# Running Wo two turns and FFN four turns behind the scores in a fused attention and FFN kernel on eight cores

## The chip, the cores and the metric

The kernel runs on the 8 cores of one Trainium2 chip. Each core computes 2 of the 16 batch elements (4,096 rows of 1,024) on its own; the cores exchange nothing. The metric is the device time of the slowest core in microseconds, the median of three runs.

## The reference

One post-norm layer in float32 on x of shape (16, 2048, 1024):

```
q = x @ Wq + bq                        16 heads of 64
k, v = x @ Wk + bk, x @ Wv + bv        2 key/value heads of 64, 8 query heads each
scores: each query against a window of 256 keys around it, no scaling; softmax
x1 = layernorm(x + attention @ Wo + bo)
W_real, W_imag: 512 x 512, each unfolded from two small factors G1, G2
out_real = x1_real @ W_real.T - x1_imag @ W_imag.T + bias_real
out_imag = x1_real @ W_imag.T + x1_imag @ W_real.T + bias_imag
y = layernorm(x1 + [out_real, out_imag])
```

## The kernel before

The 4,096 rows of a core are 32 tiles of 128 rows (NT), in groups of four. The program is written engine by engine: the order of each engine is spelled out, with semaphores between them. Matrices and activations are bfloat16 in SBUF, sums are float32 in PSUM.

A preamble builds the FFN weights (`gates`, 8 blocks: VectorE multiplies one factor into a mask, 8,192 columns in EX, and TensorE contracts it with the other factor), then projects K, V and Q of group 0.

After that comes one turn for each tile s. For tile s a turn holds three blocks of scores (`scores(s, k)`, 4 matmuls each). All three use the same four PSUM banks pS, so each waits for the exponential of the one before (`ex`, on ScalarE); two of the three are masked by VectorE (`masked`). For tile s-1 it holds the product of probabilities and values in two halves (`av`), which share banks 2 and 3, with reciprocal and scaling by VectorE (`norm`), a transpose by DMA (`attn_t`, on SyncE's queue), and the product with Wo in two halves of 8 matmuls (`wo`), to which VectorE adds the residual and of which it takes statistics (`o_residual`, `o_stats`). ScalarE makes the reciprocal standard deviation (`rstd`), VectorE normalises (`x1_norm`), and a DMA transposes again (`x1_t`). For tile s-3 a turn holds FFN in two halves of 8 matmuls (`ffn`), residual, statistics, `out_norm` and the store. In turns 0 to 27 TensorE also projects two eighths of Q and one tile of V for the next group, and in each fourth turn K. Turns 28 to 31 have no projections. A tail finishes tiles 29 to 31; there attention and x1 of the last tile are transposed by TensorE (`transposes`).

`wlist` is the table of all PSUM users in TensorE's order with their banks; the waits for a free bank (`take_w`) come from it. POOL adds the biases `bo` and `beta` and issues the loads of x, Wq and Wo, in a loop of its own. SyncE issues the x rows for the residual (`load_r`), transposes and stores in one order.

Lines in the profile: 365 is Q, 375 scores, 396 attention times values, 416 FFN, 430 Wo, 532 the exponential, 519 the copy of Q, 536 and 539 the reciprocal standard deviation, 609 the mask, 617 and 622 reciprocal and scaling of attention, 632 the residual additions, 637 and 640 statistics, 684 and 690 the normalisations.

## Time and profile before

| | |
|---|---|
| median of 3 runs | 555.35 us (554.35 to 555.6) |
| profiled execution | 555.23 us, span of its slowest core 553.6 us |
| spans of the 8 cores | 547.6 to 553.6 us |
| TensorE busy | 486.1 us, 88% of the span |
| VectorE busy | 375.3 us, 68% |
| ScalarE busy | 269.4 us, 49% |
| POOL busy | 169.0 us, 31% |
| moved by DMA | 65.14 MB |

The span runs from a core's first to its last instruction; the time of the execution also holds what lies around it. The shares are means over stages that differ: a preamble of some 40 us, turns 0 to 27 up to 463.85 us, turns 28 to 31 up to 523.47 us, and the tail.

### The profile page before, as it was taken

The numbers are of one execution on the slowest core, as the hardware profiler recorded it, in microseconds if no ns is written. First come the engines' busy times: TensorE is split into PE (matmuls) and PEld (weight loads), VectorE is DVE, ScalarE is ACT, GpSimd is POOL, SyncE is SP. The second block draws the span as 40 slices with busy tenths as digits, with TensorE's granted clock in tenths as the row PEclk, the third lists the DMA queues.
The fourth block names the chain that finished last, engine by engine and source line by source line (L and its number), as shares of the span: only waits on it lengthen the run. The fifth ranks groups of instructions, "written<-read, shape, count | busy, mean of one in ns | idle before, by whom it ended". The sixth has DMA issues, their size and how long they took to land.

```text
span 553.6 us, 11217 instructions; the slowest of 8 cores (547.6 to 553.6 us)
## 1 busy us (share of the span) xinstructions
PE 486.1 (88%) x3881; PEld 228.8 (41%) x3920; DVE 375.3 (68%) x619; ACT 269.4 (49%) x305; POOL 169.0 (31%) x118
## 2 busy tenths in 40 slices
PE   1798189999999999999999999999999997878874
PEld 1433044444444444444444444444444443333421
DVE  4404045877777777767887777777776788776766
ACT  1346334555555555555556555555556555344301
POOL 9000322333333333333333333333323322333311
PEclk9999688999999999999999999999999999888887
DMA  7999633565554655544455554455533433442222
GB/s 100 149 195 189 161 59 84 126 134 134 116 118 119 127 134 133 130 96 119 124 127 135 131 120 110 123 130 135 134 96 77 115 106 105 115 115 76 40 58 114
DMA packets 82662, 65.14 MB, mean 118 GB/s; under 512 B 67760, under 2 KB 68272, under 8 KB 82608
## 3 DMA queue, kind: packets, MB, share of 16 engines
q1 hardware_dynamic: 75840, 51.17, 34.7%
q0 software_dynamic: 6768, 13.26, 16.7%
q8 instruction: 33, 0.54, 0.4%
q14 instruction: 21, 0.17, 0.1%
HBM read 44.63 MB, written 16.78 MB: 111 GB/s over the span
## 4 chain that ended last, share of the span: by engine, by line
PE 42%; DVE 28%; issue 16%; DMA 10%; POOL 2%; DVEq 1%; ACT 1%; SPq 0%; ACTq 0%; POOLq 0%
PE pW L416 12%; PE pW L365 10%; DMA wo_sb<-wo 8%; DVE st L637 7%; PE pW L430 7%; DVE xb L632 6%; DVE xr L632 6%; PE pW L396 6%; PE pS L375 4%; DVE attn L622 3%; PE pW L350 2%; DVE EX L609 2%; DVE xb L690 2%; DMA attnT<-attn 2%; DVE Rrec L617 1%
## 5 line engine op out<-in xcount | busy, mean ns | idle before, releaser
L532 ACT ACTIVATE EX<-pS,shift 128x2048 bf16<-128x2048 f32 x96 | 188.6, 1965 | 148.1 <-PE pS L375 148.1
L315 POOL TENSOR_TENSOR xb<-x,beta_b 128x1024 f32<-128x1024 bf16 x32 | 68.2, 2133 | 240.8 <-DVE x L684 240.8
L430 PE MATMUL pW<-wo_sb,attnT 128*128 128x512 bf16 x504 | 124.2, 390 | 13.4 <-DMA attnT<-attn 9.5
L365 PE MATMUL pW<-XT,wq_sb 128*128 128x512 bf16 x512 | 119.6, 379 | 0.1
L322 POOL TENSOR_TENSOR xr<-xr,bo_b 128x1024 f32<-128x1024 f32 x32 | 75.4, 2358 | 105.6 <-DVE EX L609 81.2
L609 DVE TENSOR_TENSOR EX<-EX,mask_s 128x2048 bf16<-128x2048 bf16 x64 | 77.6, 1212 | 25.6 <-ACT EX L532 25.3
L632 DVE TENSOR_TENSOR xb<-pW,xb 128x512 f32<-128x512 f32 x60 | 41.2, 687 | 69.5 <-PE pW L416 69.5
L430 PEld LDWEIGHTS pW<-wo_sb,attnT 128*128 128x128 bf16 x512 | 47.8, 100 | 77.4 <-issue 32.0
L519 ACT ACTIVATE QT<-pW,bq_sb 128x512 bf16<-128x512 f32 x64 | 44.0, 687 | 68.4 <-PE pW L365 67.0
L396 PE MATMUL pW<-VB,EX 128*128 128x65 bf16 x1512 | 57.3, 195 | 14.5 <-DVE attn L622 14.1
L396 PEld LDWEIGHTS pW<-VB,EX 128*128 128x128 bf16 x1512 | 50.7, 98 | 40.0 <-issue 39.5
L375 PE MATMUL pS<-QT,KT 64*128 64x512 bf16 x384 | 59.6, 389 | 7.8 <-ACT EX L532 6.8
L365 PEld LDWEIGHTS pW<-XT,wq_sb 128*128 128x128 bf16 x512 | 46.2, 98 | 47.8 <-issue 0.6
L416 PE MATMUL pW<-wrt,x1T 128*128 128x512 bf16 x211 | 57.8, 393 | 7.3 <-issue 4.0
L632 DVE TENSOR_TENSOR xr<-pW,xr 128x512 f32<-128x512 f32 x64 | 44.1, 688 | 28.4 <-PE pW L430 28.3
L622 DVE TENSOR_TENSOR attn<-pW,Rrec 128x512 bf16<-128x512 f32 x63 | 43.6, 691 | 9.4 <-DVE Rrec L617 6.0
L637 DVE BATCH_NORM_STATS2 st<-xr 128x6 f32<-128x512 f32 x64 | 44.4, 694 | 7.2 <-DVE xr L632 1.0
L637 DVE BATCH_NORM_STATS2 st<-xb 128x6 f32<-128x512 f32 x64 | 44.4, 694 | 6.7 <-DVE xb L632 0.5
L416 PEld LDWEIGHTS pW<-wrt,x1T 128*128 128x128 bf16 x240 | 21.6, 100 | 38.0 <-issue 17.5
L536 ACT ACTIVATE ln<-mv,eps 128x1 f32<-128x1 f32 x64 | 18.6, 290 | 30.1 <-DVE mv L640 30.1
L416 PE MATMUL pW<-witn,x1T 128*128 128x512 bf16 x120 | 32.7, 397 | 0.0
L416 PE MATMUL pW<-wit,x1T 128*128 128x512 bf16 x120 | 31.0, 381 | 0.0
(55 smaller groups left out, 270.7 us busy)
## 6 DMA issues: line engine op xcount, KB each, us to landing
xr<-x SPq DMA_DIRECT2D x32, 512.0 KB, 3.9
y<-xb SPq DMA_DIRECT2D x32, 512.0 KB, 3.4
XT<-xt POOLq DMA_DIRECT2D x32, 256.0 KB, 4.3
wq_sb<-wq POOLq DMA_DIRECT2D x8, 256.0 KB, 20.7
wo_sb<-wo POOLq DMA_DIRECT2D x4, 512.0 KB, 40.1
bo_b<-bo SPq DMA_DIRECT2D x1, 512.0 KB, 9.4
beta_b<-beta SPq DMA_DIRECT2D x1, 512.0 KB, 6.3
attnT<-attn SPq DMA_TRANSPOSE x31, 3.3
```

Source lines behind the costliest of these rows:

```text
L315: gp.tensor_tensor(xb[:, r1 % 4 * D:(r1 % 4 + 1) * D], x1[:, r1 % 2 * D:(r1 % 2 + 1) * D], beta_b, ALU.add).then_inc(gp_b, 1)
L322: gp.tensor_tensor(xr[:, i % 4 * D:(i % 4 + 1) * D], xr[:, i % 4 * D:(i % 4 + 1) * D], bo_b, ALU.add).then_inc(gp_r, 1)
L365: i = pe.matmul(p, wq_sb[:, t * 1024 + c * 128:t * 1024 + (c + 1) * 128], rhs_x(g, c), start=c == 0, stop=c == 7)
L375: i = pe.matmul(pS[:, pair * 1024 + gq * 512:pair * 1024 + (gq + 1) * 512], KT[64 * gq:64 * gq + 64, b * KTW + (sl + c) * 128:b * KTW + (s ...
L396: i = pe.matmul(strided(u, gq * 512 + hh * 65, [[1, 65]]), EX[:, e0:e0 + 128], VB[:, v0:v0 + 65], start=c == 0 and hh == 0, stop=c == 2 an ...
L416: i = pe.matmul(p, x1T[:, r % 2 * D + c * 128:r % 2 * D + (c + 1) * 128], w[:, c % 4 * 512:(c % 4 + 1) * 512], start=c == 0, stop=c == 7)
L430: i = pe.matmul(ps, attnT[:, p % 2 * D + c * 128:p % 2 * D + (c + 1) * 128], wo_sb[:, half * 4096 + c * 512:half * 4096 + (c + 1) * 512], ...
L532: act.activation(EX[:, e0:e0 + 2048], pS, AF.Exp, bias=shift).then_inc(act_e, 1)
L609: v.tensor_tensor(e, e, ap(mask, k * 128, [[256, 128], [0, 16], [1, 128]]), ALU.mult).then_inc(dve_m, 1)
L622: v.tensor_tensor(ap(attn, p % 2 * D + pair * 256, [[2 * D, 128], [512, 2], [64, 4], [1, 64]]), strided(u, 0, [[512, 2], [65, 4], [1, 64]] ...
L632: v.tensor_tensor(buf[:, b0:b0 + 512], bank(u), buf[:, b0:b0 + 512], ALU.add).then_inc(dve_w, 1)
L637: return v.bn_stats(st[:, half * 6:(half + 1) * 6], buf[:, b0:b0 + 512])
```

## The change

Wo of a tile runs two turns behind its scores (before: one), FFN four turns (before: three). In turns 0 to 3, which have no FFN, the second Q projection and V stand between the second and third score blocks. In turns 4 to 27 the order of operations is that of before with shifted tiles. In turns 28 to 31 the FFN halves use banks 0 and 1 and stand ahead of the second attention half, and VectorE's order changes with them. The tail has a new order and holds one Wo tile and one FFN tile more. Output normalisation of tiles 24 to 30 (`ACT_OUT`) and x1 of tiles 29 and 30 (`ACT_X1`) move from VectorE to ScalarE. The second gate product is written to QT, still free then, instead of EX, and all gates precede K. SyncE waits for half of Wo and then loads `bo` and two x rows; `beta` comes after the first transpose. The last store is split in two halves. The small statistics buffers grow from two slots to four.

The core of the diff (PSUM table, who normalises, SyncE, TensorE, ScalarE, VectorE):

```diff
+            wlist += S[:1] + A[:1] + Q[:1] + A[1:] + Q[1:] + S[1:2] + F + S[2:] + O[:1] + V + K + O[1:]
...
+            wlist += S[:1] + A[:1] + F[:1] + S[1:2] + F[1:] + A[1:] + S[2:] + O
...
+    ACT_X1 = [N3, N2]
+    ACT_OUT = list(range(Q_END - 4, N1))
...
+            sp.wait_ge(d_wo[0], 2 * 16)
+            sp.dma_start(bo_b, ap(bo_d, 0, [[0, 128], [1, D]])).then_inc(d_bo, 16)
             load_r(0)
             load_r(1)
...
+                p, r1, r = s - 1, s - 3, s - 4
                 attn_t(p)
+                if s == 1:
+                    sp.dma_start(beta_b, ap(beta_d, 0, [[0, 128], [1, D]])).then_inc(d_beta, 16)
                 if r1 >= 0:
                     x1_t(r1)
-                    if r1 + 4 < NT:
-                        load_r(r1 + 4)
-                if 0 <= r < N3 - 1:
+                if s + 1 < NT:
+                    load_r(s + 1)
+                if r >= 0:
                     store(r)
...
             for s in range(NT):
-                p, r = s - 1, s - 3
+                p, o, r = s - 1, s - 2, s - 4
...
                 scores(s, 0)
                 if p >= 0:
                     av(p, 0)
-                if qkv:
-                    if j == 0:
-                        for t in range(4 * g + 4, 4 * g + 8):
-                            pe.wait_ge(d_xt[t % 8], (t // 8 + 1) * 16)
+                if s < Q_END:
+                    for landed, n in new_x:
+                        pe.wait_ge(landed, n)
+                    t = (g + 1) * 4 + j
                     q_proj((g + 1) * 8 + 2 * j)
-                if p >= 0:
+                    if p >= 0:
+                        av(p, 1)
+                    if r < 0:
+                        scores(s, 1)
+                        q_proj((g + 1) * 8 + 2 * j + 1)
+                        v_tile(take_w(("V", t)), 0, t).then_inc(pe_w, 1)
+                        scores(s, 2)
+                        if j == 0:
+                            k_proj(g + 1)
+                        if o >= 0:
+                            wo(o, 0)
+                            wo(o, 1)
+                    else:
+                        q_proj((g + 1) * 8 + 2 * j + 1)
+                        scores(s, 1)
+                        ffn(r, 0)
+                        ffn(r, 1)
+                        scores(s, 2)
+                        wo(o, 0)
+                        v_tile(take_w(("V", t)), 0, t).then_inc(pe_w, 1)
+                        if j == 0:
+                            k_proj(g + 1)
+                        wo(o, 1)
+                else:
+                    ffn(r, 0)
+                    scores(s, 1)
+                    ffn(r, 1)
                     av(p, 1)
-                if qkv:
-                    q_proj((g + 1) * 8 + 2 * j + 1)
-                scores(s, 1)
-                if r >= 0:
-                    ffn(r, 0)
-                    ffn(r, 1)
-                scores(s, 2)
-                if p >= 0:
-                    wo(p, 0)
-                if qkv:
-                    t = (g + 1) * 4 + j
-                    v_tile(take_w(("V", t)), 0, t).then_inc(pe_w, 1)
-                    if j == 0:
-                        k_proj(g + 1)
-                if p >= 0:
-                    wo(p, 1)
+                    scores(s, 2)
+                    wo(o, 0)
+                    wo(o, 1)
...
             av(N1, 0)
             av(N1, 1)
-            ffn(N3, 0)
+            wo(N2, 0)
+            wo(N2, 1)
             pe.wait_ge(d_ident, 16)
             pe.wait_ge(*emptied(("A", 2 * N1 + 1)))
             transposes(0, attn, N1 % 2)
+            ffn(N4, 0)
+            ffn(N4, 1)
             wo(N1, 0)
             wo(N1, 1)
+            ffn(N3, 0)
             ffn(N3, 1)
+            pe.wait_ge(*x1_done(N1))
+            transposes(1, x1, N1 % 2)
             ffn(N2, 0)
-            pe.wait_ge(dve_x1, N1 + 1)
-            transposes(1, x1, N1 % 2)
             ffn(N2, 1)
             ffn(N1, 0)
             ffn(N1, 1)
...
+            def minus_mean(r, mv, rs, out, nm, nb):
+
+                k = r % 4
+                act.activation(nm[:, k:k + 1], mv[:, 2 * k:2 * k + 1], AF.Copy, scale=-1.0).then_inc(act_nb, 1)
+                act.wait_ge(out, r + 1)
+                act.wait_ge(act_nb, nb_count[0] + 1)
+                act.activation(nb[:, k:k + 1], nm[:, k:k + 1], AF.Identity, scale=rs[:, k:k + 1]).then_inc(act_nb, 1)
+                nb_count[0] += 2
+                act.wait_ge(act_nb, nb_count[0])
+
+            def x1_norm(r):
...
+            def out_norm(r):
+                minus_mean(r, mv2, rs2, act_r2, nm2, nb2)
+                act.activation(xb[:, r % 4 * D:(r % 4 + 1) * D], xb[:, r % 4 * D:(r % 4 + 1) * D], AF.Identity,
+                               bias=nb2[:, r % 4:r % 4 + 1], scale=rs2[:, r % 4:r % 4 + 1]).then_inc(act_o, 1)
...
+                out = ap(EX, 0, [[2 * 6144, 128], [512, 16], [16, 32], [1, 16]])
                 if m == 1:
-                    v.wait_ge(pe_w, wpos[("G", 3)] + 1)
-                v.tensor_tensor(ap(EX, 0, [[2 * 6144, 128], [512, 16], [16, 32], [1, 16]]),
+                    out = ap(QT, 0, [[2 * 4096, 128], [512, 16], [16, 32], [1, 16]])
+                v.tensor_tensor(out,
...
+                p, o, r1, r = s - 1, s - 2, s - 3, s - 4
                 g, j = s // 4, s % 4
                 if p >= 0:
                     norm(p, 0)
-                masked(s, 0)
-                if p >= 0:
+                if s < Q_END:
+                    masked(s, 0)
+                    if p >= 0:
+                        norm(p, 1)
+                    if r1 >= 0:
+                        x1_norm(r1)
+                    if r < 0:
+                        masked(s, 1)
+                        v_out((g + 1) * 4 + j, 1)
+                        if o >= 0:
+                            o_residual(o, 0)
+                            o_stats(o, 0)
+                    else:
+                        f_residual(r, 0)
+                        f_stats(r, 0)
+                        masked(s, 1)
+                        f_residual(r, 1)
+                        f_stats(r, 1)
+                        o_residual(o, 0)
+                        o_stats(o, 0)
+                        v_out((g + 1) * 4 + j, 1)
+                        out_norm(r, 0, D)
+                    if o >= 0:
+                        o_residual(o, 1)
+                        o_stats(o, 1)
+                else:
+                    if s > Q_END:
+                        o_stats(o - 1, 1)
+                    masked(s, 0)
+                    f_residual(r, 0)
+                    x1_norm(r1)
+                    f_stats(r, 0)
+                    f_residual(r, 1)
+                    masked(s, 1)
+                    f_stats(r, 1)
                     norm(p, 1)
-                if r1 >= 0:
-                    x1_norm(r1)
-                if r >= 0:
-                    f_residual(r, 0)
-                    f_stats(r, 0)
-                masked(s, 1)
-                if r >= 0:
-                    f_residual(r, 1)
-                    f_stats(r, 1)
-                if p >= 0:
-                    o_residual(p, 0)
-                    o_stats(p, 0)
-                if g + 1 < NG:
-                    v_out((g + 1) * 4 + j, 1)
-                if 0 <= r < N3 - 1:
-                    out_norm(r)
-                if p >= 0:
-                    o_residual(p, 1)
-                    if s < NT - 1:
-                        o_stats(p, 1)
+                    o_residual(o, 0)
+                    o_stats(o, 0)
+                    o_residual(o, 1)
```

What this moves, at three places. First, TensorE from the third score block of one turn to the first of the turn after the next: before, in the turn that has the first Wo product (turn 1; L375 scores, L396 attention times values, L365 Q, L430 Wo, L355 V):

```order
L375 MATMUL pS<-QT,KT 128x512 x4
L396 MATMUL pW<-VB,EX 128x65 x24
L365 MATMUL pW<-XT,wq_sb 128x512 x8
L396 MATMUL pW<-VB,EX 128x65 x24
L365 MATMUL pW<-XT,wq_sb 128x512 x8
L375 MATMUL pS<-QT,KT 128x512 x8
L430 MATMUL pW<-wo_sb,attnT 128x512 x8
L355 MATMUL pW<-wv_sb,XT 128x128 x8
L430 MATMUL pW<-wo_sb,attnT 128x512 x8
L375 MATMUL pS<-QT,KT 128x512 x4
```

and of the change, the turn that has its first Wo product (turn 2; L403 scores, L424, L393 Q, L383 V, L458 Wo):

```order
L403 MATMUL pS<-QT,KT 128x512 x8
L424 MATMUL pW<-VB,EX 128x65 x24
L393 MATMUL pW<-XT,wq_sb 128x512 x8
L424 MATMUL pW<-VB,EX 128x65 x24
L403 MATMUL pS<-QT,KT 128x512 x4
L393 MATMUL pW<-XT,wq_sb 128x512 x8
L383 MATMUL pW<-wv_sb,XT 128x128 x8
L403 MATMUL pS<-QT,KT 128x512 x4
L458 MATMUL pW<-wo_sb,attnT 128x512 x16
L403 MATMUL pS<-QT,KT 128x512 x4
```

Both attention halves now come ahead of the second score block with only one Q projection, the other stands with V ahead of the third, and Wo, one turn later, in one piece of 16 behind it.

Second, TensorE in a turn without projections (turn 29), before (L416 FFN):

```order
L375 MATMUL pS<-QT,KT 128x512 x4
L396 MATMUL pW<-VB,EX 128x65 x48
L375 MATMUL pS<-QT,KT 128x512 x4
L416 MATMUL pW<-wrt,x1T 128x512 x4
L416 MATMUL pW<-witn,x1T 128x512 x4
L416 MATMUL pW<-wit,x1T 128x512 x4
L416 MATMUL pW<-wrt,x1T 128x512 x4
L375 MATMUL pS<-QT,KT 128x512 x4
L430 MATMUL pW<-wo_sb,attnT 128x512 x16
```

and of the change (L444 FFN):

```order
L403 MATMUL pS<-QT,KT 128x512 x4
L424 MATMUL pW<-VB,EX 128x65 x24
L444 MATMUL pW<-wrt,x1T 128x512 x4
L444 MATMUL pW<-witn,x1T 128x512 x4
L403 MATMUL pS<-QT,KT 128x512 x4
L444 MATMUL pW<-wit,x1T 128x512 x4
L444 MATMUL pW<-wrt,x1T 128x512 x4
L424 MATMUL pW<-VB,EX 128x65 x24
L403 MATMUL pS<-QT,KT 128x512 x4
L458 MATMUL pW<-wo_sb,attnT 128x512 x16
```

The two attention halves, 48 matmuls in a row before, are parted by both FFN halves and a score block.

Third, VectorE from the Wo addition of one such turn into the next, before (L637 and L640 statistics, L617 and L622 attention scaling, L609 mask, L684 x1):

```order
L632 TENSOR_TENSOR xr<-pW,xr 128x512
L637 BN_STATS st<-xr 128x6
L640 BN_AGGR mv<-st 128x2
L617 RECIPROCAL Rrec<-pW 128x8
L622 TENSOR_TENSOR attn<-pW,Rrec 128x2x256
L609 TENSOR_TENSOR EX<-EX,mask_s 128x2048
L617 RECIPROCAL Rrec<-pW 128x8
L622 TENSOR_TENSOR attn<-pW,Rrec 128x2x256
L684 TENSOR_SCALAR x<-xr,mv,rs 128x1024
```

and of the change (L716 additions, L721 and L724 statistics, L701 and L706 attention scaling, L693 mask, L770 x1):

```order
L716 TENSOR_TENSOR xr<-pW,xr 128x512
L721 BN_STATS st<-xr 128x6
L716 TENSOR_TENSOR xr<-pW,xr 128x512
L701 RECIPROCAL Rrec<-pW 128x8
L706 TENSOR_TENSOR attn<-pW,Rrec 128x2x256
L721 BN_STATS st<-xr 128x6
L724 BN_AGGR mv<-st 128x2
L693 TENSOR_TENSOR EX<-EX,mask_s 128x2048
L716 TENSOR_TENSOR xb<-pW,xb 128x512
L770 TENSOR_SCALAR x<-xr,mv,rs 128x1024
```

The scaling of attention now precedes the second statistics of the Wo tile before, and the mask and the FFN addition precede x1.

## Rows read from the trace of the kernel before

**Rows 1.** Busy time by stage: stretch, length, PE, PEld, DVE, ACT, POOL, PEclk, DMA, GB/s

```profile
35.00:60.00 25.00, 18.39 (x139) 7.97 (x137) 6.90 (x9) 15.49 (x14) 0.53 (x1) 0.99 0.93 177
60.00:78.00 18.00, 9.05 (x59) 4.39 (x60) 3.77 (x8) 3.71 (x4) 5.71 (x4) 0.63 0.55 132
140.00:240.00 100.00, 97.39 (x754) 45.16 (x762) 75.06 (x126) 54.69 (x61) 34.98 (x21) 1.00 0.54 123
480.00:520.00 40.00, 31.34 (x239) 14.13 (x238) 28.95 (x48) 17.55 (x18) 11.13 (x5) 0.83 0.38 93
```

**Rows 2.** The chain that ended last, first 70 us: start, us, what

```profile
13.74 44.13 DMA wo_sb<-wo
...
59.32 8.74 DMA attnT<-attn
```

**Rows 3.** Loads of x tiles 4 to 7, then of Wo: issue, landing

```profile
L282 POOL DMA_DIRECT2D XT<-xt x4: 646/658/671, 10.1 to 11.7; - x4
...
DMA to landing us min/median/max: 24.7/26.3/28.8
...
DMA to landing us min/median/max: 33.1/40.1/44.1
```

**Rows 4.** TensorE in order of time, turns 0 to 4: start, us, what, [idle before]

```profile
40.73 3.61 PE L365 MATMUL pW<-XT,wq_sb 128*128 128x512 bf16 x16
...
47.13 0.61 PE L375 MATMUL pS<-QT,KT 64*128 64x512 bf16 x4 [2.25 <-ACT EX L532]
...
49.95 0.61 PE L375 MATMUL pS<-QT,KT 64*128 64x512 bf16 x4
...
68.95 3.19 PE L430 MATMUL pW<-wo_sb,attnT 128*128 128x512 bf16 x7 [9.54 <-DMA attnT<-attn]
...
89.86 0.61 PE L375 MATMUL pS<-QT,KT 64*128 64x512 bf16 x4
...
95.49 0.60 PE L375 MATMUL pS<-QT,KT 64*128 64x512 bf16 x4
...
104.13 0.60 PE L375 MATMUL pS<-QT,KT 64*128 64x512 bf16 x4
```

**Rows 5.** TensorE in order of time, turn 28 to the tail

```profile
463.85 0.60 PE L375 MATMUL pS<-QT,KT 64*128 64x512 bf16 x4
...
467.60 0.89 PE L396 MATMUL pW<-VB,EX 128*128 128x65 bf16 x24 [2.31 <-DVE attn L622]
...
505.07 0.61 PE L375 MATMUL pS<-QT,KT 64*128 64x512 bf16 x4
...
509.17 0.60 PE L375 MATMUL pS<-QT,KT 64*128 64x512 bf16 x4
...
523.47 0.89 PE L396 MATMUL pW<-VB,EX 128*128 128x65 bf16 x24
...
530.55 5.30 PE L430 MATMUL pW<-wo_sb,attnT 128*128 128x512 bf16 x16 [3.24 <-DVE attnT L697]
```

**Rows 6.** VectorE in order of time, FFN additions of turns 28 and 29

```profile
473.21 0.69 DVE L632 TENSOR_TENSOR xb<-pW,xb 128x512 f32<-128x512 f32 x1 [2.89 <-PE pW L416]
...
487.61 0.69 DVE L632 TENSOR_TENSOR xb<-pW,xb 128x512 f32<-128x512 f32 x1 [2.17 <-PE pW L416]
```

**Rows 7.** Instructions grouped by form, ScalarE and VectorE: count | busy us, mean ns

```profile
L532 ACT ACTIVATE EX<-pS,shift 128x2048 bf16<-128x2048 f32 x96 | 188.6, 1965 | 148.1 <-PE pS L375 148.1
L519 ACT ACTIVATE QT<-pW,bq_sb 128x512 bf16<-128x512 f32 x64 | 44.0, 687 | 68.4 <-PE pW L365 67.0
L536 ACT ACTIVATE ln<-mv,eps 128x1 f32<-128x1 f32 x64 | 18.6, 290 | 30.1 <-DVE mv L640 30.1
...
L637 DVE BATCH_NORM_STATS2 st<-xb 128x6 f32<-128x512 f32 x64 | 44.4, 694 | 6.7 <-DVE xb L632 0.5 <-DVE mv L640 0.2
...
L632 DVE TENSOR_TENSOR xr<-pW,xr 128x512 f32<-128x512 f32 x64 | 44.1, 688 | 28.4 <-PE pW L430 28.3
...
L690 DVE TENSOR_SCALAR xb<-xb,mv,rs 128x1024 f32<-128x1024 f32 x32 | 25.7, 803 | 0.8 <-ACT rs L539 0.8
```

250 lines of the change are left out of this document (145 added, 105 removed).

## The prediction

> **What bounds the kernel now.** I read the stages first, then the chain that ended last, then TensorE, VectorE and the landings around the two holes that these show.
>
> The busy time by stage [rows 1] says where there is room. From 140 to 240 us TensorE is busy 97.39 of 100 us at full granted clock: the middle is TensorE's. From 60 to 78 us it is busy 9.05 of 18 us at 0.63. From 480 to 520 us it is busy 31.34 of 40 us at 0.83, while VectorE has 28.95 us: neither is full, so they wait for each other.
>
> The chain [rows 2] explains the first hole. The pieces of Wo are issued by 13.74 us, and the last needs 44.13 us to land, at 57.87. SyncE's queue stands behind that wait, so the transpose of tile 0's attention goes out only at 59.32, behind three loads, and lands 8.74 us later. TensorE's first Wo product therefore starts at 68.95 after 9.54 us of idling [rows 4], and turn 4 starts at 104.13.
>
> The second hole is in the turns without projections [rows 5]. The second attention half waits 2.31 us for VectorE, which is still finishing the statistics of the Wo tile before. VectorE in turn [rows 6] waits 2.17 us for FFN's product, 14.40 us after the one before. It is a ring: VectorE idles while TensorE waits for it, and the reverse. Turns 28 to 31 take 463.85 to 523.47, 59.62 us, and the tail from there to the end of the span 30.1 us.
>
> **Gates and the first projections: 0.** The second gate product no longer waits for TensorE to have read EX, and the eight gate blocks run before K, while x is still landing. But turn 0's first projection needs x tiles 4 to 7, and the last of these is issued at 11.7 and takes 28.8 us [rows 3]: 40.5 us. In the kernel before that projection started at 40.73 [rows 4]. So the time saved ahead is waited for there, unless x lands sooner now that the output bias and two x rows go out only after half of Wo; at most 2 us, and I take none. What gates 4 to 7 cost in their new place is hidden by the wait for x; without that cover it is the same work as before.
>
> **Turns 0 to 3: -24.5 us.** In these turns nothing of FFN runs, and Wo only from turn 2. The least spacing of two score blocks is the exponential between them: 47.13 to 49.95, 2.82 us [rows 4]. After its first score block a turn now holds both attention halves and one projection: 89.86 to 95.49 is 5.63 us with two projections, two take 3.61, so 3.8 with one. A pair of Wo halves behind a score block takes 505.07 to 509.17, 4.10 us [rows 5].
>
> - Turn 0: projection 40.6, second scores 42.4, third 45.2, end 48.0.
> - Turn 1: 48.0 + 3.8 + 2.8 + 2.8 = 57.4, no Wo.
> - Turns 2 and 3: 3.8 + 2.8 + 4.1 = 10.7 each, so turn 4 starts at 78.8.
>
> That is 25.3 us ahead of 104.13. Tile 0's Wo product is due at about 64.6 us. Its weights landed at 57.87 before. The attention transpose is queued behind the output bias and two x rows, which now go out when half of Wo has landed. In the kernel before, the pieces of Wo landed 33.1 to 44.1 us after issue [rows 3]; without those loads beside the first half I put that half at 47 to 51 us. Three such loads and the transpose behind them took 8.74 us [rows 2] with nothing beside them; from 53.5, when turn 1's attention is scaled, that is 62. Beside Wo's second half it can be up to 8 us more, 70. So the wait there is 0 to 5 us; I charge 0.8, near the lower end, since the loads start before the transpose. Behind that wait on TensorE stand turn 3's scores and everything after. The bias of x by POOL and the residual follow the same landings and are due later.
>
> **Turns 4 to 27: 0.** The order on TensorE, VectorE and ScalarE is that of before with older tile numbers; transposes, loads, stores and POOL's additions keep their distance to their users, the Wo operand gains a turn. The 359.7 us from 104.13 to 463.85 stay, plus or minus 4.
>
> **Turns 28 to 31: -14.6 us.** FFN's halves now fill TensorE between the scores and the second attention half, into banks 0 and 1, and VectorE does the reciprocal and scaling of attention before the statistics left over from the last turn. So the wait of 2.31 us loses its cause. What is late next is VectorE itself: its period of 14.40 less the wait of 2.17 is 12.2 us of work and small gaps [rows 6]; the normalisation of the output, 803 ns [rows 7], moves to ScalarE, leaving 11.4. TensorE needs about 10 (31.34 us in 40 at 0.83, over turns of 14.9). ScalarE has three exponentials of 1.965 and, new, a normalisation of 1,024 columns. No row has that one: its bounds are the 687 ns for 512 columns and the 1,965 ns for 2,048 [rows 7]; a line through the two gives 1.1. With six tiny ones, of which the longest has 290 ns [rows 7], and the waits between them that is about 9 us, under 11.4. The next turn's first exponential stands behind it in ScalarE's order and can come a microsecond late, and the product behind it has that much slack. The first of the four turns starts with no statistics left over: I take 45.0 us for 59.6.
>
> **Tail: +0.7 us.** The work moved behind the scores comes back here: Wo of tile 30 and FFN of tile 28 are two pairs more, 3.5 us each (4.10 less a score block of 0.6). TensorE now has six pairs, 21.0 us, two attention halves and two blocks of transposes, together about 23.5, without the 3.24 us wait that tile 31's Wo had at 530.55 [rows 5], because other products stand in between. VectorE's part is about as long: four operations of 0.69 a tile and a short aggregate are 3.0 us [rows 7], six tiles 18, and the attention, two copies, one normalisation and the leftover statistics some 5. After the last product come one addition, statistics, normalisation and store, 6 to 7 us. 23.5 and a lag of about one are 24.3, and 6.5 makes 30.8 against 30.1. If each of the two pairs costs its full length on top of the old tail it is +7.
>
> **Sum.** The profiled span of 553.6 - 24.5 - 14.6 + 0.7 is 515.2; 1.6 us lie around the span (555.23 less 553.6): **517 us**. That execution is 0.1 us under the median of 555.35. A measurement tells about 0.2% from no change here.
>
> **Rivals.**
>
> 1. *The early gain is partly a new wait.* The transpose of tile 0 is late by 5 us rather than 0.8, and TensorE comes back from it at half clock, as it did at 68.95 (7 Wo matmuls in 3.19 us, where 16 matmuls of the same size took 3.61 at 40.73 [rows 4]). For it: transposes share the queue with the three loads. Against: Wo is due two turns later. 517 + 4 + 3 = 524 us.
> 2. *The last turns trade one ring for another.* ScalarE's output normalisation waits for VectorE's last statistics of a turn, the next exponential for it, and VectorE's next mask for that: turns of 13.5 instead of 11.3, and the tail keeps +4 because ScalarE also normalises tiles 29 and 30 there. 517 + 9 + 3 = 529 us. Against: my account leaves VectorE full and the mask is third in its order.
> 3. *The change does not do what it says in the tail or the start:* the added pairs cost +7 and the landings eat 8 us of the early gain: 531 us.
> 4. *Slower: the clock.* TensorE runs at 1.2 GHz wherever it does not run back to back, so in turns 0 to 3 and from turn 28 to the end. TensorE's work there is some 36 of the 38 us of turns 0 to 3, 4 times 10, and 23.5 us; doubled, it exceeds what covers it by about 33, 35 and 23: 517 + 91 = 608 us. The point from which it decides is 38 us of such loss, a bit under half of those stretches. For it: the granted clock of 0.83 and 0.63 in the two holes. Against: from 35 to 60 us TensorE is busy only 18.39 of 25 us, with waits, and the granted clock is 0.99 [rows 1].
>
> On the fourth, the Trainium skill ("TensorE: Matmul & The Clock Gate", "A second HAM failure mode: psum-queue depth-cycling") says that a kernel whose TensorE pauses briefly and often between groups of matmuls, as it waits for PSUM banks, swings between the two clock levels and loses the time to re-warm. It speaks against turns 28 to 31, where TensorE will wait up to a microsecond per turn for banks. By that rule at the 0.83 of [rows 1] the 10 us become 12, above VectorE's 11.4: my estimate is 519 instead of 517. The row at 0.99 speaks against it, the row at 0.83 for it; 519 lies in the forecast's own range.
>
> **How the numbers follow.** The forecast has 0.6, with a range of its own of 510 to 521 (early gain 20 to 27, last turns 12 to 16, tail -1 to +3, not all at one end); rival 1 has 0.14, rival 2 0.13, rival 3 0.08, rival 4 0.03; 0.02 are for better than 510. From 509 to 530 lie about 8 in 10. All but rival 4 and 0.01 of an unknown are faster by far more than 0.2%: faster 0.95, same 0.01, slower 0.04.
>
> **What would show it.** Right: no TensorE wait over 2 us between 48 and 80 us; turn 4's first scores near 79 us; 359 to 361 us from there to turn 28; score blocks of turns 29 to 31 near 11.3 us apart per turn with VectorE busy over 90%; granted clock near 1.0 there; last Wo near 12 us before TensorE's end. Wrong: a wait for the attention transpose before the first Wo, ScalarE named as the releaser of VectorE's mask in turns 29 to 31, a granted clock of 0.5 in either stretch, or turns 4 to 27 off by more than 4 us.

## The result, and the profile after

The change takes 534.97 us (median of 4 runs, 533.34 to 536.38) beside 554.85 us for the kernel before in the same session: a ratio of 0.9652, 95% interval 0.9603 to 0.9702. It is faster by 3.5%, but by half of what the forecast of 517 us said (0.93), and outside its range of 509 to 530. In a few executions the cores of one die ran far longer; medians and ratios here are of the others. The profiled execution took 533.34 us with a span of 531.8 us on its slowest core (core 3; the cores lie between 523.9 and 531.8).

The table cuts the spans at three rows of TensorE that every profile has: the first score block of turn 4, that of turn 28, and the first attention product behind the last score block. The columns are us.

| | start to turn 4 | turns 4 to 27 | turns 28 to 31 | tail | span |
|---|---|---|---|---|---|
| before [rows 4, 5] | 104.13 | 359.72 | 59.62 | 30.1 | 553.6 |
| forecast | 79.6 | 359.7 | 45.0 | 30.8 | 515.2 |
| after | 81.88 | 359.11 | 55.22 | 35.6 | 531.8 |

So the first two columns came out as forecast, to 2.3 and 0.6 us. Nearly the whole error of 16.6 us in the span stands in the last 91 us: 10.2 in turns 28 to 31 and 4.8 in the tail.

The stages after, with the columns of [rows 1] (stretch, length, busy us of PE, PEld, DVE, ACT, POOL, PEclk, DMA, GB/s):

```profile
60.00:78.00 18.00, 18.00 (x178) 9.52 (x177) 11.14 (x19) 12.52 (x11) 5.54 (x5) 0.94 0.57 146
82.00:441.00 359.00, 354.28 (x2834) 163.73 (x2831) 271.62 (x456) 197.34 (x222) 118.77 (x69) 1.00 0.49 121
441.00:496.00 55.00, 44.91 (x369) 20.15 (x368) 42.38 (x68) 32.04 (x39) 17.31 (x8) 0.91 0.38 96
496.00:532.00 36.00, 25.45 (x162) 12.18 (x160) 24.59 (x44) 13.12 (x31) 9.41 (x5) 0.92 0.42 104
```

The hole from 60 to 78 us is gone: 18.00 us busy instead of 9.05. From 441 to 496 us neither TensorE (44.91 of 55) nor VectorE (42.38) is full, at a granted clock of 0.91: a second hole is still there.

TensorE in order of time (start, us, what, idle before and its releaser) says what made it. The first rows answer to [rows 4], those from 440.99 on to [rows 5]; L403 are the score blocks, L424 the attention products, L444 FFN, L458 Wo:

```profile
58.80 1.03 PE L403 MATMUL pS<-QT,KT 64*128 64x512 bf16 x4 [2.21 <-ACT EX L578]
59.77 1.50 PE L424 MATMUL pW<-VB,EX 128*128 128x65 bf16 x24
61.08 2.39 PE L393 MATMUL pW<-XT,wq_sb 128*128 128x512 bf16 x8
...
67.49 3.63 PE L458 MATMUL pW<-wo_sb,attnT 128*128 128x512 bf16 x16
71.05 0.60 PE L403 MATMUL pS<-QT,KT 64*128 64x512 bf16 x4
...
81.88 0.60 PE L403 MATMUL pS<-QT,KT 64*128 64x512 bf16 x4
...
440.99 0.60 PE L403 MATMUL pS<-QT,KT 64*128 64x512 bf16 x4
...
457.04 1.87 PE L444 MATMUL pW<-wrt,x1T 128*128 128x512 bf16 x4 [4.01 <-DMA x1T<-x]
458.70 1.91 PE L444 MATMUL pW<-witn,x1T 128*128 128x512 bf16 x4
...
472.31 1.87 PE L444 MATMUL pW<-wrt,x1T 128*128 128x512 bf16 x4 [2.69 <-DMA x1T<-x]
...
487.28 1.02 PE L444 MATMUL pW<-wrt,x1T 128*128 128x512 bf16 x4 [3.14 <-DMA x1T<-x]
...
496.21 0.89 PE L424 MATMUL pW<-VB,EX 128*128 128x65 bf16 x24
...
501.33 5.30 PE L458 MATMUL pW<-wo_sb,attnT 128*128 128x512 bf16 x16 [3.50 <-DMA attnT<-attn]
```

The first Wo product starts at 67.49 with no wait, where the kernel before waited 9.54 us. In turns 29 to 31 FFN's first product waits 4.01, 2.69 and 3.14 us for the transpose of its operand, and behind two of these waits it runs at half clock (4 matmuls in 1.87 us instead of 1.02; the granted clock from 457 to 461 us is 0.50). In the tail Wo of tile 30 waits 3.50 us for its transpose and its 16 matmuls take 5.30 us instead of 3.63. All eight cores show these four waits (3.9 to 4.3, 2.4 to 3.1, 2.9 to 3.4, and 1.8 to 4.3 us).

Why a transpose is late is read from the engine that writes its source and from the queue that issues it. VectorE in turn 28 (L770 writes x1, L693 is the mask on the exponentials, L724 ends FFN's statistics, L706 is the scaling of attention; the row at 451.30 is the second half):

```profile
445.90 0.81 DVE L770 TENSOR_SCALAR x<-xr,mv,rs 128x1024 bf16<-128x1024 f32 x1
...
447.81 2.38 DVE L693 TENSOR_TENSOR EX<-EX,mask_s 128x2048 bf16<-128x2048 bf16 x1
...
450.89 0.21 DVE L724 BATCH_NORM_AGGREGATE mv<-st 128x2 f32<-128x12 f32 x1
...
451.30 0.69 DVE L706 TENSOR_TENSOR attn<-pW,Rrec 128x512 bf16<-128x512 f32 x1
```

SyncE's issues in turns 28 and 29 (start and length of the issue, then what is issued):

```profile
452.13 1.37 SPq L260 DMA_TRANSPOSE attnT<-attn  x1
453.65 1.22 SPq L267 DMA_TRANSPOSE x1T<-x  x1
...
467.57 1.22 SPq L260 DMA_TRANSPOSE attnT<-attn  x1
468.94 1.25 SPq L267 DMA_TRANSPOSE x1T<-x  x1
```

x1 is written by 446.71. Its transpose goes out at 453.65, 6.9 us later, because SyncE issues the attention transpose of the same turn first, and that one waits for the second scaling, done at 451.99. The change put that scaling, which before stood ahead of x1, behind x1, the FFN additions and statistics and the second mask. From 453.65 the transpose needs some 3 us to land, and FFN starts at 457.04. One engine's order moved, and an operand that has nothing to do with attention came late through a third engine's queue.

And the mask at 447.81 takes 2.38 us where it takes 1.22 in other places; POOL at that moment adds a bias:

```profile
446.97 2.13 POOL L341 TENSOR_TENSOR xb<-x,beta_b 128x1024 f32<-128x1024 bf16 x1 [6.96 <-DVE x L770]
```

### The profile page after: what moved, and what is told of

The parts are those of the page before. It is cut to its first block, busy times and chain, and to the rows that moved or that the text cites. A ratio compares the mean times of both kernels' runs of the same rounds, so it can differ in the third digit from the quotient of the medians.

```text
span 531.8 us, 11293 instructions; the slowest of 8 cores (523.9 to 531.8 us)
## 1 busy us (share of the span) xinstructions
PE 486.2 (91%) x3920; PEld 227.7 (43%) x3920; DVE 371.7 (70%) x611; ACT 283.6 (53%) x332; POOL 169.0 (32%) x118
## 4 chain that ended last, share of the span: by engine, by line
PE 54%; DVE 23%; issue 13%; DMA 6%; ACT 1%; DVEq 1%; SPq 1%; POOL 1%; ACTq 0%; POOLq 0%
PE pW L393 15%; PE pW L444 15%; PE pW L458 7%; DVE st L721 6%; PE pW L424 6%; PE pS L403 6%; DVE xb L716 5%; DVE xr L716 5%; DMA XT<-xt 3%; DVE attn L706 3%; PE pW L378 3%; DMA x1T<-x 2%; PE pW L383 1%; DVE EX L693 1%; ACT EX L578 1%
## 5 line engine op out<-in xcount | busy, mean ns | idle before, releaser
L458 PE MATMUL pW<-wo_sb,attnT 128*128 128x512 bf16 x504 | 119.9, 384 | 3.5 <-DMA attnT<-attn 3.5
L393 PE MATMUL pW<-XT,wq_sb 128*128 128x512 bf16 x512 | 120.3, 380 | 0.0
L693 DVE TENSOR_TENSOR EX<-EX,mask_s 128x2048 bf16<-128x2048 bf16 x64 | 81.8, 1278 | 21.5 <-ACT EX L578 21.5
L716 DVE TENSOR_TENSOR xb<-pW,xb 128x512 f32<-128x512 f32 x61 | 42.0, 688 | 67.2 <-PE pW L444 67.2
L458 PEld LDWEIGHTS pW<-wo_sb,attnT 128*128 128x128 bf16 x504 | 46.4, 99 | 65.5 <-issue 18.5
L444 PE MATMUL pW<-wrt,x1T 128*128 128x512 bf16 x244 | 64.5, 388 | 9.8 <-DMA x1T<-x 9.8
L393 PEld LDWEIGHTS pW<-XT,wq_sb 128*128 128x128 bf16 x512 | 46.3, 98 | 49.5 <-issue 2.8
L424 PEld LDWEIGHTS pW<-VB,EX 128*128 128x128 bf16 x1512 | 50.8, 98 | 31.2 <-issue 29.7
L403 PE MATMUL pS<-QT,KT 64*128 64x512 bf16 x384 | 59.0, 386 | 4.0 <-ACT EX L578 3.0
L424 PE MATMUL pW<-VB,EX 128*128 128x65 bf16 x1512 | 57.1, 194 | 5.0 <-DVE attn L706 5.0
L716 DVE TENSOR_TENSOR xr<-pW,xr 128x512 f32<-128x512 f32 x63 | 43.3, 687 | 13.6 <-PE pW L458 13.6
L706 DVE TENSOR_TENSOR attn<-pW,Rrec 128x512 bf16<-128x512 f32 x63 | 43.6, 692 | 9.1 <-DVE Rrec L701 5.7
L721 DVE BATCH_NORM_STATS2 st<-xr 128x6 f32<-128x512 f32 x64 | 44.4, 693 | 6.4 <-DVE xr L716 0.5
L721 DVE BATCH_NORM_STATS2 st<-xb 128x6 f32<-128x512 f32 x64 | 44.2, 693 | 5.9 <-DVE xb L716 0.5
L444 PEld LDWEIGHTS pW<-wrt,x1T 128*128 128x128 bf16 x244 | 21.8, 99 | 42.9 <-issue 21.4
L444 PE MATMUL pW<-witn,x1T 128*128 128x512 bf16 x120 | 32.3, 393 | 0.0
L444 PE MATMUL pW<-wit,x1T 128*128 128x512 bf16 x124 | 31.9, 379 | 0.0
```

Source lines behind the costliest of these rows:

```text
L393: i = pe.matmul(p, wq_sb[:, t * 1024 + c * 128:t * 1024 + (c + 1) * 128], rhs_x(g, c), start=c == 0, stop=c == 7)
L403: i = pe.matmul(pS[:, pair * 1024 + gq * 512:pair * 1024 + (gq + 1) * 512], KT[64 * gq:64 * gq + 64, b * KTW + (sl + c) * 128:b * KTW + (s ...
L424: i = pe.matmul(strided(u, gq * 512 + hh * 65, [[1, 65]]), EX[:, e0:e0 + 128], VB[:, v0:v0 + 65], start=c == 0 and hh == 0, stop=c == 2 an ...
L444: i = pe.matmul(p, x1T[:, r % 2 * D + c * 128:r % 2 * D + (c + 1) * 128], w[:, c % 4 * 512:(c % 4 + 1) * 512], start=c == 0, stop=c == 7)
L458: i = pe.matmul(ps, attnT[:, p % 2 * D + c * 128:p % 2 * D + (c + 1) * 128], wo_sb[:, half * 4096 + c * 512:half * 4096 + (c + 1) * 512], ...
L693: v.tensor_tensor(e, e, ap(mask, k * 128, [[256, 128], [0, 16], [1, 128]]), ALU.mult).then_inc(dve_m, 1)
```

## The experiments

**The theory:** in turns 28 to 31 SyncE's order costs the gain (about 10 us there), the tail's order costs 4 to 5 us more through the same late scaling, and the mask beside POOL's addition sets what is left. **The rivals:** VectorE or ScalarE are the pace anyway; the added tail work is simply longer; POOL's collision is the first cause. Each row of the table names one kernel below and cuts its profiled span as above (us). The profiles are of different cores. Where no long wait is left (versions 3 and 5) the eight cores of a kernel agree within 0.4 us in the two middle columns; in the change they lie between 53.9 and 58.2 and between 32.2 and 36.4, so there a difference of 2 us says little.

| | turn 28 starts | turns 28 to 31 | tail | median of runs |
|---|---|---|---|---|
| the change | 440.99 | 55.2 | 35.6 | 534.97 |
| x1's transpose first | 439.77 | 46.0 | 36.0 | 524.32 |
| another tail order | 441.16 | 55.9 | 35.7 | 534.58 |
| both (version 3) | 440.74 | 46.0 | 31.2 | 519.53 |
| both, and POOL later (version 5) | 442.16 | 41.6 | 31.1 | 515.52 |
| POOL later alone | 440.46 | 54.5 | 36.4 | 533.41 |
| scaling earlier | 440.87 | 49.0 | 31.9 | 522.69 |
| last turns as before | 441.40 | 59.1 | 30.5 | 531.63 |

**1. x1's transpose ahead of attention's** in SyncE's queue from turn 28 on, nothing else:

```diff
+                if s >= Q_END:
+                    x1_t(r1)
                 attn_t(p)
...
-                if r1 >= 0:
+                if 0 <= r1 and s < Q_END:
                     x1_t(r1)
```

> In turns 28 to 31 SyncE issues the transpose of x1 ahead of that of attention; nothing else changes. Queue order theory: the waits of 4.0, 2.7 and 3.1 us for x1's transpose go, and with them the half clock behind them; turns 28 to 31 take 45 to 48 us instead of 55.2, the time is 525 to 528 us. Rival, VectorE's pace (its mask took 2.38 us beside POOL's addition instead of 1.21, so VectorE has nearly the full turn to do): the waits move to another name and at most 3 us come back, 532 us. Rival, landings (the transposes are late because stores and loads share the engines): the waits for x1's transpose shrink by under 1 us each, 533 us or more. The wait of 3.5 us for the attention transpose in the tail stays in all of them.

Measured: 524.32 us, ratio 0.9465 (0.9445 to 0.9485). SyncE's issues and then TensorE's rows of this kernel (its lines are 2 higher, as in all rows below but those of the kernel before):

```profile
445.61 1.22 SPq L267 DMA_TRANSPOSE x1T<-x  x1
450.90 1.22 SPq L260 DMA_TRANSPOSE attnT<-attn  x1
```

```profile
450.07 0.60 PE L405 MATMUL pS<-QT,KT 64*128 64x512 bf16 x4
450.92 0.89 PE L426 MATMUL pW<-VB,EX 128*128 128x65 bf16 x24 [0.25 <-DVE attn L708]
454.38 0.61 PE L405 MATMUL pS<-QT,KT 64*128 64x512 bf16 x4 [0.84 <-ACT EX L580]
...
461.58 0.60 PE L405 MATMUL pS<-QT,KT 64*128 64x512 bf16 x4
...
473.19 0.60 PE L405 MATMUL pS<-QT,KT 64*128 64x512 bf16 x4
...
491.51 5.12 PE L460 MATMUL pW<-wo_sb,attnT 128*128 128x512 bf16 x16 [4.14 <-DMA attnT<-attn]
```

The waits for x1T are gone, turns 29 and 30 take 11.5 and 11.6 us from first score block to first score block, and the four turns take 46.0 us for the forecast's 45.0. The tail's wait stays. Two operations exchanged in SyncE's queue are worth 10.65 us: the theory holds, and it is the largest part of the miss.

**2 and 3. Another tail order**, alone and with the first edit: FFN of tile 28, whose operand is there, comes ahead of Wo of tile 30, on TensorE, VectorE and ScalarE. TensorE's part (banks and the two other engines follow):

```diff
-            wo(N2, 0)
-            wo(N2, 1)
+            ffn(N4, 0)
+            ffn(N4, 1)
             pe.wait_ge(d_ident, 16)
             pe.wait_ge(*emptied(("A", 2 * N1 + 1)))
             transposes(0, attn, N1 % 2)
-            ffn(N4, 0)
-            ffn(N4, 1)
+            wo(N2, 0)
+            wo(N2, 1)
```

> FFN of tile 28 and the transposes by TensorE stand ahead of Wo of tile 30 in the tail; the turns before are untouched. Queue order theory: x1's transpose of tile 28 is itself issued behind the attention transpose of tile 30, so FFN waits nearly as long as Wo did (a wait of 3 to 5 us, now for x1): 533 to 537 us, no gain. Rival (the tail waits only for the last transpose in line, and any other work fills it): the wait goes and the time is 529 to 531 us.

> Both edits together. Queue order theory: x1 of tile 28 is transposed well before the tail, FFN fills the time in which the attention transpose of tile 30 lands, so the tail loses its wait and half clock: 4 to 5 us under the first edit alone, 520 to 524 us, more than the sum of the two edits by themselves. Rival (edits add up): the sum of the two single gains.

Measured: alone 534.58 us, ratio 0.9670 (0.9631 to 0.9709), no better than the change; with the first edit 519.53 us, ratio 0.9379 (0.9363 to 0.9394). Alone, FFN of tile 28 is the product that waits at the tail's beginning, 3.42 us, since x1's transpose stands behind attention's there too. With both, no such wait is left and the tail takes 31.2 us for the forecast's 30.8. An edit worth nothing alone is worth 4.8 us once the queue is mended.

**4. The gates as in the kernel before**, all else as in the change (order of the gate blocks and EX in place of Q's space). TensorE's order; banks, ScalarE and VectorE follow:

```diff
-            for n in range(8):
+            for n in range(4):
                 gates(n)
...
+            for n in range(4, 8):
+                gates(n)
```

> The gate blocks and the second gate product go back to their places before the change; the rest is the change. My step priced this part at 0 because x tiles 4 to 7 land late anyway: 534 to 536 us, with turn 4 starting within 1 us of where it does in the change. Rival: the gates in the hole before K save their 1.6 us and warm TensorE for K, and this loses 2 to 3 us: 537 to 538 us.

Measured: 534.68 us, ratio 0.9645 (0.9627 to 0.9662); turn 4 starts at 81.26 instead of 81.88. The gates' part is worth nothing, as forecast.

**5 and 6. POOL's addition behind the second mask** in turns 28 to 31, added to version 3, and alone on the change:

```diff
-                        gp.wait_ge(dve_m, 2 * i + 1)
+                        gp.wait_ge(dve_m, 2 * i + (1 if i < Q_END else 2))
```

> Both edits (x1's transpose ahead of attention's in SyncE's queue, and the new tail), and POOL's addition of beta in turns 28 to 31 waits for the second mask, so that it no longer runs beside it. With the two edits alone the turns are 11.6 us apart, VectorE idles under 0.2 us, and the second mask takes 2.38 us. Theory (VectorE is the pace, and 1.17 us of it is the mask running beside POOL): the mask takes 1.2 us, the turns are 10.4 to 10.6 us apart, TensorE's 10 being next, and the time is 3 to 5 us under the two edits alone, 515 to 517 us. Rival (the mask is slow for another reason, or POOL's later addition is waited for by VectorE): the mask stays over 2 us or a new wait takes its place; 519 to 521 us.

> The change with POOL's addition of beta held back behind the second mask in turns 28 to 31, SyncE's order left as it is. Queue order theory: VectorE's second mask is ahead of the scaling of attention, so the attention transpose and x1's behind it go out about 1 us earlier per turn; 3 us at most: 531 to 533 us, with the waits for x1's transpose of 2 to 3 us still there. Rival (VectorE's work is itself the pace of the change): 4 to 5 us, 530 us, and no waits for x1's transpose.

Measured: on version 3 515.52 us, ratio 0.9307 (0.9284 to 0.9331); alone 533.41 us, ratio 0.9628 (0.9605 to 0.9652), not to be told from the change. The second mask of turn 29 on VectorE, in version 3 and then in version 5:

```profile
459.17 2.38 DVE L695 TENSOR_TENSOR EX<-EX,mask_s 128x2048 bf16<-128x2048 bf16 x1
```

```profile
459.54 1.21 DVE L695 TENSOR_TENSOR EX<-EX,mask_s 128x2048 bf16<-128x2048 bf16 x1
```

The mask is long beside POOL's addition and nowhere else, and in version 3 that is 1.17 us a turn on the engine that sets the pace. The turns shorten from 11.6 to 10.4 us, which is TensorE's own work. TensorE's first score blocks of the four turns in version 5, and the stretch itself:

```profile
442.16 0.60 PE L405 MATMUL pS<-QT,KT 64*128 64x512 bf16 x4
...
452.46 0.61 PE L405 MATMUL pS<-QT,KT 64*128 64x512 bf16 x4
...
462.81 0.61 PE L405 MATMUL pS<-QT,KT 64*128 64x512 bf16 x4
...
473.36 0.60 PE L405 MATMUL pS<-QT,KT 64*128 64x512 bf16 x4
```

```profile
442.00:484.00 42.00, 41.75 (x380) 19.74 (x379) 39.63 (x69) 32.24 (x40) 15.56 (x8) 1.00 0.56 132
```

TensorE is busy 41.75 of 42 us at full granted clock. Alone the edit moves nothing, since FFN then waits for its transpose anyway (4.17, 2.42 and 2.43 us): a shorter operation on an engine that others wait for pays only once it is the last to end. This version beats both kernels.

**7. The scaling earlier instead of the queue mended:** VectorE's second scaling ahead of the second mask, SyncE's order left as the change has it.

```diff
                     f_residual(r, 1)
+                    norm(p, 1)
                     masked(s, 1)
                     f_stats(r, 1)
-                    norm(p, 1)
```

> The change with SyncE's order left as it is; VectorE scales the second attention half of turns 28 to 31 ahead of the second mask and FFN statistics instead of after them, some 3.2 us earlier. Queue order theory: what holds x1's transpose is only the attention transpose ahead of it, which waits for this scaling; the waits of 4.0, 2.7 and 3.1 us shrink to under 1 us, turns 28 to 31 take 45 to 48 us, and the tail's wait for the attention transpose shrinks as well: 522 to 527 us without touching the queue. Rival (x1's transpose is slow in itself): waits as before, 533 to 536 us.

Measured: 522.69 us, ratio 0.9431 (0.9400 to 0.9462). The waits for x1T are 3.47, 0.59 and 0.75 us, and the one for attnT in the tail is 1.76. The first stays over the 1 us that I expected: x1's transpose goes out 3.3 us sooner in its turn than in the change (at 450.20), but lands 5.6 us later where it took 3.1; what slows it is not shown. This is the same cause taken away at its other end: the wait is made of the scaling's place on VectorE and of what stands behind its transpose, and either edit ends half of the waits or more.

**8. The last four turns as in the kernel before** (orders, banks and normalisations of turns 28 to 31), with the start and the lags of the change. TensorE's part:

```diff
-                    ffn(r, 0)
+                    av(p, 1)
                     scores(s, 1)
+                    ffn(r, 0)
                     ffn(r, 1)
-                    av(p, 1)
```

> The change with the order, banks and normalisations that turns 28 to 31 had before (attention halves together, FFN behind the second scores on banks 2 and 3, output normalisation on VectorE), the lags of two and four turns kept. Accounting of my theory: the new order brought only 4.4 us of its 14.6, since the queue took the rest, so this is 538 to 541 us, with turns of 14.4 to 15.9 us and the waits of 2.0 to 2.3 us for VectorE's scaling of attention, and none for x1's transpose. The tail's wait for the attention transpose goes as well, which gives 2 to 5 us back: 534 to 539 us in all. Rival (the longer lag alone already removes the ring of waits): 525 us or less.

Measured: 531.63 us, ratio 0.9584 (0.9550 to 0.9617), under the 534 to 539 us of my theory and over its rival's 525. Its median is 3.3 us under that of the change, though the two intervals overlap slightly. Its four turns take 59.1 us, as before, with the old waits for VectorE's scaling (1.96 to 2.56 us), but its tail takes 30.5 us, near the forecast's 30.8 and 0.4 us more than the old tail with its wait of 3.24 us. So the added tail work costs next to nothing, the start gives nearly the whole gain (21.8 of the 22.6 us by which the span is shorter), and the new order of the last turns, as made, gained 4 us in the turns and gave back 5 in the tail.

**9. VectorE's account.** Version 3, with the output of tiles 24 to 27 normalised by VectorE again (the list of who normalises; the calls on the two engines follow):

```diff
-    ACT_OUT = list(range(Q_END - 4, N1))
+    ACT_OUT = list(range(Q_END, N1))
```

> The version with x1's transpose first and the old tail order (519.53 us), with one thing undone: in turns 28 to 31 the output of tiles 24 to 27 is normalised by VectorE again (803 ns a tile in the kernel before), not by ScalarE. Theory that these turns run at VectorE's pace once SyncE's queue is mended: 11.6 us a turn become 12.4, so 522 to 523 us. Rival, the turns wait for ScalarE's normalisation (1.24 us) and two rings share them: VectorE gets 0.8 more work and ScalarE 1.24 less, 518 to 520.

Measured: 522.72 us, ratio 0.9435 (0.9405 to 0.9464). TensorE in turns 29 and 30 of this kernel, second and third score blocks:

```profile
460.93 0.61 PE L405 MATMUL pS<-QT,KT 64*128 64x512 bf16 x4 [1.42 <-ACT EX L580]
465.03 0.60 PE L405 MATMUL pS<-QT,KT 64*128 64x512 bf16 x4
...
473.27 0.61 PE L405 MATMUL pS<-QT,KT 64*128 64x512 bf16 x4 [1.42 <-ACT EX L580]
477.37 0.60 PE L405 MATMUL pS<-QT,KT 64*128 64x512 bf16 x4
```

The turns are 12.34 us apart (465.03 to 477.37), 0.74 more than the 11.6 of version 3, for 0.80 us of work handed back. With the queue mended and POOL in the way, these turns run at VectorE's pace, as the forecast had them.

**10 and 11. What made the start.** The change moved two things there: Wo is due two turns behind, and SyncE's loads go out around tile 0's transpose instead of ahead of it. Each was tried without the other. First the change with SyncE's first loads as before:

```diff
-            sp.wait_ge(d_wo[0], 2 * 16)
+            sp.wait_ge(d_wq[7], 16)
             sp.dma_start(bo_b, ap(bo_d, 0, [[0, 128], [1, D]])).then_inc(d_bo, 16)
             load_r(0)
             load_r(1)
+            sp.wait_ge(d_wo[1], 2 * 16)
+            sp.dma_start(beta_b, ap(beta_d, 0, [[0, 128], [1, D]])).then_inc(d_beta, 16)
+            load_r(2)
+            load_r(3)
...
-                if s == 1:
-                    sp.dma_start(beta_b, ap(beta_d, 0, [[0, 128], [1, D]])).then_inc(d_beta, 16)
...
-                if s + 1 < NT:
+                if s >= 3 and s + 1 < NT:
```

> The change, but SyncE starts as in the kernel before: output bias and two x rows behind the last piece of Wq, then a wait for all of Wo, the other bias and two x rows, and only then the transpose of tile 0's attention. The two-turn lag of Wo and the four-turn lag of FFN stay. By the kernel before that transpose would land at about 68 us; the first Wo product was due at 67.5 in the change. Theory that the lag is what gains at the start, and the load order nothing beside it: 535 to 537 us, turn 4 at 82 to 84. Rival, the load order is needed as well: the first Wo waits 4 us or more and TensorE comes back at half clock, 540 to 544 us.

Then the kernel before with the change's load order alone (the reverse of that diff, the other bias and two x rows behind the first attention transpose):

> The kernel before with nothing changed but SyncE's loads at the start: output bias and two x rows go out when half of Wo has landed, the other bias and two x rows behind the transpose of tile 0's attention; Wo still one turn behind the scores. Theory that the 9.54 us wait of the first Wo product is made of SyncE's queue, and that this alone ends most of it: the transpose goes out at 55.5 us instead of 59.3, lands at 60 to 62, and the product (due at 59.4) waits 1 to 3: 546 to 549 us. Rival, Wo itself and its neighbours on the DMA engines set it: 552 to 555 us.

Measured: the lag with the old loads 542.44 us, ratio 0.9795 (0.9750 to 0.9840); the new loads with the old lag 548.74 us, ratio 0.9908 (0.9877 to 0.9939). TensorE's first Wo product and the first score block of turn 4 in the first of the two, and the same in the second with the product that waits behind Wo:

```profile
73.08 5.15 PE L460 MATMUL pW<-wo_sb,attnT 128*128 128x512 bf16 x16 [4.91 <-DMA attnT<-attn]
...
88.98 0.61 PE L405 MATMUL pS<-QT,KT 64*128 64x512 bf16 x4
```

```profile
59.47 3.57 PE L430 MATMUL pW<-wo_sb,attnT 128*128 128x512 bf16 x8
...
68.70 0.89 PE L396 MATMUL pW<-VB,EX 128*128 128x65 bf16 x24 [2.94 <-DVE VB L601]
...
97.05 0.60 PE L375 MATMUL pS<-QT,KT 64*128 64x512 bf16 x4
```

With the old loads the transpose goes out at 59.86, lands 12.87 us later, and the first Wo, even two turns late, waits 4.91 us and runs at 5.15 us instead of 3.63. My theory that the lag suffices fell; its rival was right, 7.5 us. With the new loads in the kernel before, the transpose goes out at 55.59 and lands 3.2 us later, and the first Wo starts at 59.47 without a wait; before it went out at 59.32 and took 8.74 us. So the 9.54 us of [rows 4] were made of the queue and of a slow landing, some 3.7 and 5.5 us. But the second bias and the x rows now land late for their own users. POOL and then VectorE in this kernel:

```profile
64.36 2.34 POOL L322 TENSOR_TENSOR xr<-xr,bo_b 128x1024 f32<-128x1024 f32 x1 [24.18 <-DMA beta_b<-beta]
```

```profile
66.87 0.69 DVE L632 TENSOR_TENSOR xr<-pW,xr 128x512 f32<-128x512 f32 x1 [6.76 <-POOL xr L322]
```

POOL's addition of the first bias waits here for the second, since one semaphore counts both; the change gave each its own. The two gains add up: to the start of turn 4 (104.13 before, 81.88 with both) the lag with the old loads brings 15.2 us, the new loads with the old lag 7.1, and both 22.3; by the medians of the eight cores it is 16.1, 4.9 and 22.9. Each brings its part without the other.

**12. Both cures of the scaling at once:** version 5 with the second scaling ahead of the second mask too (the diff of 7).

> The fastest version so far (x1's transpose first, old tail order, POOL's addition behind the second mask: 515.56 us) and in addition VectorE's second scaling of attention ahead of the second mask and the FFN statistics in turns 28 to 31. Theory that the turns of 10.4 us there are now TensorE's (its work is about 10) and nothing queues behind the scaling any more: 515 to 516 us, the same. Rival, the scaling still delays the attention transposes and thereby Wo: 512 to 514 us. A second rival, the mask comes later and the second attention half waits for it: 517 to 520 us.

Measured: 517.59 us, ratio 0.9339 (0.9316 to 0.9362), beside 0.9307 (0.9284 to 0.9331) for version 5: no gain, by the medians a loss of 2 us. TensorE in turn 30:

```profile
466.43 0.61 PE L405 MATMUL pS<-QT,KT 64*128 64x512 bf16 x4 [0.79 <-ACT EX L580]
```

Turns 29 to 31 now each have such a wait of 0.78 to 0.90 us for ScalarE's exponential (0.18 or less in version 5), and the turns are 11.2 us. The step in between can be read from VectorE, in this kernel and then in version 5:

```profile
450.57 0.21 DVE L726 BATCH_NORM_AGGREGATE mv<-st 128x2 f32<-128x12 f32 x1
```

```profile
450.90 0.21 DVE L726 BATCH_NORM_AGGREGATE mv<-st 128x2 f32<-128x12 f32 x1
```

The aggregate of FFN's statistics, which ScalarE's output normalisation and the next exponential stand behind, now starts 0.64 us ahead of turn 29 (451.21) instead of 1.56 (452.46), since the scaling went ahead of it. That the 0.9 us reach TensorE this way is read from the trace and was not tried apart. It is the change's own fault once more, in the other direction: whatever is put first on VectorE delays what another queue has behind the rest.

## Why the prediction was wrong, point by point

- **Gates and first projections, 0:** right. The edit undone moves the time by 0.3 us, and the first score block of the eight cores stands at 36.5 to 40.9 us, where the kernel before had 37.4 to 42.4.
- **Turns 0 to 3, -24.5:** right in mechanism, 2.3 us too much; turn 4 at 81.88 instead of 79.6. The Wo product that I charged with 0.8 us waits 0; tile 0's transpose lands at 61.5 (54.41 plus 7.1), near my 62. Turn 1 starts at 49.30 instead of 48.0. What I left out is in turn 2: behind 2.21 us of idling its score block, attention half and projection run at half clock (1.03, 1.50 and 2.39 us instead of 0.61, 0.89 and 1.89, together 1.5 us). That wait follows from my own 2.8 us between score blocks with nothing else due, and yet I had named no wait over 2 us as a sign of being right. Over the eight cores turn 4 starts between 76.3 and 81.9 (98.1 to 104.1 before).
- **Turns 4 to 27, 0:** right, 359.11 us for 359.72.
- **Turns 28 to 31, -14.6:** this step failed; the measured term is -4.4. I wrote that VectorE "does the reciprocal and scaling of attention before the statistics left over from the last turn" and that "what is late next is VectorE itself". The first holds for the first half alone. The second half's scaling was moved behind the second mask and FFN's statistics, and behind it on SyncE stand the attention transpose and then x1's. I counted VectorE's work and not who waits for its last result in another engine's queue. The run with x1's transpose first has 46.0 us, so that one queue is most of the miss. Its 11.6 us a turn for my 11.4 are luck, for two errors cancel. I took 14.40 less one wait, 12.2, for VectorE's work, where [rows 1] has it busy 28.95 of 40 us, 10.8 in a turn of 14.9; and I did not foresee the 1.17 us of the mask beside POOL's addition. Without that addition VectorE is busy 39.63 of 42 us, 9.8 in a turn of 10.4, and the pace is TensorE's.
- **Tail, +0.7:** failed for the same cause; measured +5.5 (on the eight cores the tail takes 32.2 to 36.4 us, before 28.5 to 30.4). I let other products stand in front of tile 31's Wo and did not see that tile 30's, the first of the tail, hangs on the same late scaling. With that scaling earlier, with both orders mended or with the old last turns the tail takes 31.9, 31.2 and 30.5 us, so my 30.8 was the right size of the work.
- **The rivals.** Rival 1, a late transpose of tile 0, did not happen in the change, but the run with the old loads shows the mechanism and price that I gave it (4.91 us of wait, half clock behind, 7.5 us in all). Rival 2 named the last turns but a ring through ScalarE; no row of turns 29 to 31 has VectorE's mask waiting for that ScalarE normalisation. Once the queue is mended, TensorE's second score block waits 0.84 us a turn for the exponential that stands behind it on ScalarE, far less than the rival's price. Rival 3's +7 in the tail is near the +5.5, though the cause is a wait and not the work. At 531 us it came nearest to the time by luck: its other half, 8 us lost at the start, did not happen. Rival 4, the clock: the granted clock is 0.91 from 441 to 496 us, but it falls behind the long waits (0.50 from 457 to 461) and is 1.00 there as soon as they are gone.

On that last point the Trainium skill ("TensorE: Matmul & The Clock Gate", "A second HAM failure mode: psum-queue depth-cycling") tells of a kernel whose TensorE pauses briefly and often and swings between its clock levels. The trace does not show that for the pauses here: with x1's transpose first, TensorE waits twice a turn, 0.25 to 0.84 us each, and the granted clock from 440 to 485 us is 1.00.

## What to carry to other kernels

When an operation is moved later on one engine, list what waits for it in each in-order queue, and then what stands behind that in the queue; here a scaling moved behind six steps of VectorE held up a transpose that did not read it, for 6.9 us. Cost a reordering by its landings and not by the engines' totals alone: a ring that is opened closes again at the next late operand, and an edit worth nothing alone (the tail, POOL's addition) can be worth 4 to 5 us once the wait in front is gone. In the start, a lag and the order of the loads, tried each without the other, gained 15.2 and 7.1 us of the 22.3 that both bring: try the parts of a change apart before calling them dependent.

## What the runs showed of the hardware that I had not expected

- VectorE's mask (128x2048, bf16) makes little headway while POOL adds a bias to 128x1024 (bf16 in, f32 out). In the four last turns of the change the two run side by side for 1.29, 0.42, 0.84 and 0.84 us, and the mask takes 2.38, 1.50, 1.92 and 1.92 us, 1.17, 0.29, 0.71 and 0.71 more than the usual 1.21. With POOL moved away all eight masks there take 1.20 to 1.22. The mask at 77.74 in turn 3, 1.47 us of it beside the same addition, takes 2.55. POOL's addition keeps its 2.13 to 2.15, and the scaling at 451.30, beside another addition of POOL's (450.33 to 452.69), keeps its 0.69: not every operation of VectorE suffers. The mask reads both operands from SBUF, the scaling one of its two from PSUM; whether that sets them apart was not tried.
- The length of a wait does not say by itself whether TensorE comes back at half clock. In the change it did after 2.21, 2.69, 3.50 and 4.01 us, and did not after 3.14; with SyncE's old loads it did not after 2.21 us in turn 2 (4 matmuls of a score block in 0.61). What decides it was not tried.
- ScalarE's normalisation of 1,024 columns takes 1.24 us; the line through two other forms in the forecast gave 1.1.
